# A two-pass message-passing kernel: TensorE's signals read later in the first pass, messages kept in SBUF and sums six pairs behind in the second

## The chip, the cores and the metric

The kernel runs on one core of one Trainium2 chip. The metric is the device time of one execution in microseconds (us). Below, PE is TensorE, DVE is VectorE, ACT is ScalarE, POOL is GpSimd and SP is SyncE.

## The reference

Two graph layers over 6,250 nodes of 256 features and 106,250 edges sorted by destination (`dst`):

```python
# layer 0
msg = relu(x[src] + edge_attr)
agg = segment_sum(msg, dst)
h = x + (x + agg)
f = gelu(bn1(h) @ W1.T + b1) @ W2.T + b2
x = layernorm(x + bn2(h + f))
# layer 1
h = gelu((x[src] + edge_attr) @ W1m + b1m)
agg = segment_sum(h @ W2m + b2m, dst) / max(degree, 1)
u = gelu(agg @ W1u + b1u) @ W2u + b2u
x = layernorm(x + layernorm_affine(x + u))
```

The kernel pulls `W1m` apart: `z = edge_attr @ W1m` is made for each edge, and `y = x @ W1m + b1m` for each node, so that layer 1's message is `gelu(z + y[src])`.

## The kernel before, in words

Edges are taken in 104 groups of 1,024 (`G`), a group in 4 **pairs** of 2 tiles of 128 edges; 416 pairs in all (`M`). Position `j` (0 to 3) is the pair's place in its group. Sixteen pairs are a **round** (`ROUND`), and each engine runs a loop over rounds in which all 16 pairs are written out (`rounds`, L83 and L95 in the order's rows). An engine does step `n` (pair `n` and what hangs on it) in `first_pass(i, s)` and `second_pass(i, s)`, with `n = 16 i + s`; only semaphores tie the engines.

**First pass**, step `n`. POOL gathers `x[src]` into one of 16 message slots, two indirect DMAs a pair (L564), and may do so once pair `n-16` is summed (`pair_summed`). ACT copies the edge rows to PSUM (`move_edges`, L735), DVE adds (`add_edges`, L1307), ACT takes the ReLU in place (`relu`, L739), PE multiplies by the 0/1 matrix `sel` to sum by destination (`sums`, L999) and, for the last three of a group's eight tiles, makes `z` ahead of time (`ahead`, L1024). PE tells of sums by `pair_summed` after `j` = 1 and `j` = 3. Readers of that signal: ACT's `keep_two` (L749, at `j` = 3 of the same group), `keep_third` (L755) and `copy_sums` (L782), both at `j` = 0 of the next group; DVE's `accumulate_group` (L1263, at `j` = 3 of the next group) and `selection` (L1250); POOL. The copied sums come back to PE, which turns them (`turn_group`, L989, L993, at `j` = 1). Every 242 nodes, the node layer runs in stages; `STAGES_A` says at which step after the first each stage stands: PE's `z1`, `z2`, `uT`, `x1T`, `y0` and `y1` are read two steps later, by `g`, `t`, `st`, `x1Ts` and `yr`.

**Second pass**, step `n`. POOL gathers `y[src]`, once the add of pair `n-16` is done (`added`). PE makes `z` for `j` < 3 into one of four PSUM banks (`product`, L1055; signal `z_made`), ACT puts the kept `z` for the rest (`put_z`, L765), DVE adds the gathered rows into the bank (`add_rows`, L1319), ACT takes the Gelu twice, once rounded to fp32r (`m_hi`, L774) and once in place in the bank (L775), DVE subtracts to get the rest (`low_part`, one step later, `m_lo`, L1325), and PE sums both parts four pairs behind (`sums_split`, L1072, on `act_low`). A bank is free for pair `n` when pair `n-4`'s low part is done (`act_low`). POOL's limits in the first and in the second pass:

```python
                if n >= ROUND:
                    pool.wait_ge(pair_summed, n - ROUND + 1)
...
                if n >= ROUND:
                    pool.wait_ge(added, M + n - ROUND + 1)
```

`LAST_A`, `LAST_B`, `COPIES`, `TURNS` and `ADDITIONS` place what is left near the end of each pass.

## Time and profile before

| | |
|---|---|
| median of 3 runs | 2640.73 us (2636.21 to 2643.21) |
| the profiled execution: its time | 2638.62 us |
| the profiled execution: its span | 2636.8 us |
| mean granted TensorE clock | 0.896 |
| busy: PE, DVE, ACT, POOL | 78%, 55%, 50%, 62% of the span |
| gathers (L564), both passes | 831 of 967 ns and 816 of 981 ns |
| mean DMA rate | 215 GB/s |

The first pass takes the span up to about 1,275 us, the second the rest. POOL's busy share leaves out the 0.30 us of issue between two gathers. A wait ends in a row by whoever signalled last as the profile sees it; "remote" is a signal that it can't put down to an instruction, and PE's late ones often stand so.

### The profile page before, as it was taken

What the parts mean: (1) busy time and instruction counts of PE and PEld (TensorE: products, weight loads), DVE (VectorE), ACT (ScalarE), POOL (GpSimd) and SP (SyncE); (2) the same over time, 40 slices, a digit from 0 to 9 for tenths busy, and PEclk for the clock granted to TensorE, in tenths of its full rate; (3) what the DMA queues carried; (4) which work ended last, traced back from release to release, by engine and by line L of the source; (5) the groups of instructions that cost most, each with busy time, mean ns of one, the idle gap of its engine ahead of it and who ended that gap; (6) DMA issues with size and microseconds to landing.
All of it is one profiled execution on the core that took longest, in us unless ns stands there. A gap on an engine that the chain in (4) does not pass through costs nothing.

```text
span 2636.8 us, 37413 instructions
## 1 busy us (share of the span) xinstructions
PE 2050.2 (78%) x9234; PEld 1657.4 (63%) x9234; DVE 1457.9 (55%) x3208; ACT 1307.7 (50%) x2691; POOL 1628.3 (62%) x1689
## 2 busy tenths in 40 slices
PE   4688878778787887878457888788788788787787
PEld 3566666666665665656346666666666666666666
DVE  3355554554555545555344666665666666566666
ACT  4555555555555555555233545444454454454453
POOL 6666666666666666664466656666566666666650
PEclk9889989889898998999768889888988889989997
DMA  7788888878888887886555666666566666666661
GB/s 218 249 276 267 268 262 264 273 253 278 263 263 273 265 271 262 263 272 217 155 153 171 185 179 188 184 181 179 175 183 190 182 192 184 176 190 189 176 186 46
DMA packets 347352, 566.93 MB, mean 215 GB/s; under 512 B 48104, under 2 KB 213604, under 8 KB 347284
## 3 DMA queue, kind: packets, MB, share of 16 engines
q1 hardware_dynamic: 267098, 347.29, 42.8%
q0 software_dynamic: 79824, 218.08, 26.9%
q10 hardware_dynamic: 362, 0.85, 0.1%
q14 instruction: 50, 0.41, 0.1%
q8 instruction: 18, 0.29, 0.0%
HBM read 499.54 MB, written 66.49 MB: 215 GB/s over the span
## 4 chain that ended last, share of the span: by engine, by line
PE 44%; another core or an unknown queue 17%; issue 15%; DVE 12%; ACT 7%; DVEq 3%; DMA 1%; ACTq 0%; POOL 0%; POOLq 0%
PE bank L999 13%; PE bank L1055 10%; PE bank L1024 6%; PE bank L1072 4%; DVE m_lo L1325 3%; PE bank L896 3%; PE bank L969 2%; ACT m_all L739 2%; DVE m_all L1307 1%; PE bank L948 1%; ACT bank L775 1%; PE bank L981 1%; DVE bank L1319 1%; DVEq L1269 1%
## 5 line engine op out<-in xcount | busy, mean ns | idle before, releaser
L564 POOL DMA_INDIRECT m_all<-y_scratch,src_u x831 | 803.8, 967 | 487.0 <-DVE bank L1319 251.3
L564 POOL DMA_INDIRECT m_all<-in_x,src_p x816 | 800.6, 981 | 398.9 <-issue 219.1
L999 PE MATMUL bank<-m_all,sel 128*128 128x257 f32 x1664 | 494.1, 422 | 145.7 <-ACT m_all L739 76.9
L1055 PE MATMUL bank<-w1m_sb,e_all 128*128 128x256 f32 x2076 | 582.5, 423 | 17.5 <-issue 17.5
L1319 DVE TENSOR_TENSOR bank<-bank,m_all 128x512 f32<-128x512 f32 x416 | 289.3, 696 | 446.8 <-remote 217.6
L1072 PE MATMUL bank<-m_lo,sel 128*128 128x256 f32 x831 | 285.8, 364 | 263.1 <-DVE m_lo L1325 189.0
L999 PEld LDWEIGHTS bank<-m_all,sel 128*128 128x128 f32 x1664 | 326.7, 208 | 253.4 <-issue 166.7
L1055 PEld LDWEIGHTS bank<-w1m_sb,e_all 128*128 128x128 f32 x2076 | 423.8, 216 | 80.8 <-issue 25.4
L1024 PE MATMUL bank<-w1m_sb,ez 128*128 128x256 f32 x1248 | 366.4, 421 | 116.7 <-issue 113.8
L774 ACT ACTIVATE m_hi<-bank 128x512 fp32r<-128x512 f32 x416 | 247.9, 596 | 294.8 <-DVE bank L1319 151.2
L1024 PEld LDWEIGHTS bank<-w1m_sb,ez 128*128 128x128 f32 x1248 | 256.3, 210 | 181.1 <-issue 141.7
L1072 PEld LDWEIGHTS bank<-m_lo,sel 128*128 128x128 f32 x831 | 172.2, 207 | 305.0 <-issue 197.0
L739 ACT ACTIVATE m_all<-m_all 128x512 f32<-128x512 f32 x416 | 261.9, 630 | 190.8 <-DVE m_all L1307 116.6
L1263 DVE TENSOR_TENSOR acc<-acc,bank 128x240 f32 (+1 forms) x208 | 74.9, 360 | 474.5 <-remote 273.1
L1307 DVE TENSOR_TENSOR m_all<-bank,m_all 128x512 f32<-128x512 f32 x416 | 282.4, 686 | 63.0 <-ACT bank L735 34.6
L765 ACT COPY bank<-e_all 128x256 f32<-128x256 f32 x208 | 99.1, 476 | 396.7 <-remote 215.5
L1325 DVE TENSOR_TENSOR m_lo<-bank,m_hi 128x512 fp32r<-128x512 f32 x416 | 283.4, 681 | 17.7 <-ACT bank L775 12.7
L775 ACT ACTIVATE bank<-bank 128x512 f32<-128x512 f32 x416 | 246.6, 593 | 0.0
L735 ACT COPY bank<-e_all 128x512 f32<-128x512 f32 x416 | 242.8, 584 | 0.8 <-issue 0.8
L1072 PE MATMUL bank<-m_hi,sel 128*128 128x256 f32 x831 | 233.2, 301 | 3.2 <-issue 3.2
L749 ACT COPY zc<-bank 128x512 f32<-128x512 f32 x104 | 60.8, 585 | 321.2 <-remote 194.8
L1072 PEld LDWEIGHTS bank<-m_hi,sel 128*128 128x128 f32 x831 | 174.3, 210 | 8.9 <-issue 5.5
(176 smaller groups left out, 2030.4 us busy)
## 6 DMA issues: line engine op xcount, KB each, us to landing
e_all<-in_edge SPq DMA_DIRECT2D x416, 256.0 KB
e_all<-in_edgeT SPq DMA_DIRECT2D x208, 256.0 KB
ez<-in_edgeT SPq DMA_DIRECT2D x104, 384.0 KB
z_scratch<-zc SPq DMA_DIRECT2D x104, 384.0 KB
e_all<-z_scratch SPq DMA_DIRECT2D x104, 256.0 KB
e_all<-in_edgeT SPq DMA_DIRECT2D x104, 128.0 KB
e_all<-z_scratch SPq DMA_DIRECT2D x104, 128.0 KB
m_all<-y_scratch,src_u POOLq DMA_INDIRECT x831
```

Source lines behind the costliest of these rows:

```text
L564: pool.indirect_dma_start(out=m_sb[n % ROUND][:, t, :], out_offset=None, in_=table, in_offset=bass.IndirectOffsetOnAxis(ap=sources(g, u), ...
L735: act.copy(e_bank(s)[:], e_all[:, s % ERING, :]).then_inc(e_moved, 1)
L739: act.activation(m_sb[s], m_sb[s], ACT.Relu).then_inc(act_made, 1)
L774: act.activation(hi, z, ACT.Gelu).then_inc(act_high, 1)
L775: act.activation(z, z, ACT.Gelu).then_inc(act_made, 1)
L999: return pe.matmul(psum[:, 0:D + 1], selection[:, u, :].bitcast(F32), m_all[:, slot, u % 2, 0:D + 1], start=(u == 0), stop=(u == TILES - 1 ...
L1024: pe.matmul(ahead_bank[a // 2][:, a % 2 * D:(a % 2 + 1) * D], ez_sb[q % 2][:, k, a * P:(a + 1) * P], w1m_sb[:, k, :], start=(k == 0), stop ...
L1055: last = pe.matmul(z_bank(s)[:, t * D:(t + 1) * D], eT_sb[s % ERING][:, k, t * P:(t + 1) * P], w1m_sb[:, k, :], start=(k == 0), stop=(k == ...
L1072: last = pe.matmul(bank[q % 2][:, 0:D], sel[q % 2][:, u, :], part[s % ZBANKS][:, t * D:(t + 1) * D], start=(u == 2 * j + tile_of(i, s) and ...
L1307: dve.tensor_tensor(m_sb[s], e_bank(s)[:].rearrange("p (t d) -> p t d", d=D), m_sb[s], ALU.add).then_inc(added, 1)
L1319: dve.tensor_tensor(z if in_place else m, z, m, ALU.add).then_inc(done, 1)
L1325: dve.tensor_tensor(lo, z, hi.bitcast(F32), ALU.subtract).then_inc(act_low, 1)
```

## The change

In the first pass, ACT's `keep_two` moves from `j` = 3 to `j` = 0 of the next group, `copy_sums` from `j` = 0 to `j` = 1, and `keep_third` from `j` = 0 to `j` = 2; DVE's `accumulate_group` moves one step later (`j` = 0, for the group before the last); each node stage that reads PE reads it three steps later instead of two; PE does a pair's sums ahead of its `ahead`, and the third `ahead` at `j` = 2 instead of 3; SP writes the kept `z` two steps later.

In the second pass, DVE adds into the message slot in SBUF, ACT takes both Gelus from there, `low_part` writes over the slot (`m_low` is the same memory as `m_all`, seen as fp32r), `m_hi` has 8 buffers, and PE sums six pairs behind (`LAG`). A PSUM bank is free when `added` says so. POOL may gather pair `n` once the add of pair `n-9` is done, instead of `n-16`. ACT puts `z` after the Gelu and not around it. ACT copies a group's sums at `j` = 1 instead of 0.

The parts of the diff below are, in order: constants, SBUF, POOL; ACT's `gelu`, second pass and first pass; PE's first and second pass; DVE's `low_part` and first pass.

```diff
+LAG = 6
-STAGES_A = dict(xt=-10, xc=0, h=0, f=1, z1=2, d0=1, d1=2, d2=3, g=4, z2=5, t=7, u=8, uT=9, st=11, dev0=12, dev1=13,
-                x1=14, x1T=15, xa=15, xb=16, x1Ts=17, xab=18, y0=18, y1=18, yr=20, y=22)
+STAGES_A = dict(xt=-10, xc=0, h=0, f=1, z1=2, d0=1, d1=2, d2=3, g=5, z2=6, t=9, u=10, uT=11, st=14, dev0=15, dev1=16,
+                x1=17, x1T=18, xa=18, xb=19, x1Ts=21, xab=21, y0=22, y1=22, yr=25, y=27)
...
+        with nc.sbuf_tensor("m_low", [P, ROUND, 2, D + 4], F32R) as m_low:
+            lo_sb = [m_low[:, s, :, 0:D] for s in range(ROUND)]
         m_all = sb("m_all", [P, ROUND, 2, D + 4])
...
-        m_hi, m_lo = ([sb(f"{n}{j}", [P, 2 * D], F32R) for j in range(ZBANKS)] for n in ("m_hi", "m_lo"))
+        m_hi = [sb(f"m_hi{j}", [P, 2, D], F32R) for j in range(2 * ZBANKS)]
...
-                    pool.wait_ge(added, M + n - ROUND + 1)
+                    pool.wait_ge(added, M + n - ROUND + LAG + 2)
...
-                if s % PAIRS == 3 and not (known(i) and ROUND * i + s < ZBANKS):
-                    act.wait_ge(pair_summed, M + ROUND * i + s - ZBANKS + 1)
-                z, hi = (a[:, tile_of(i, s) * D:2 * D] for a in (z_bank(s), m_hi[s % ZBANKS]))
-                act.activation(hi, z, ACT.Gelu).then_inc(act_high, 1)
-                act.activation(z, z, ACT.Gelu).then_inc(act_made, 1)
+                m, hi = (a[:, tile_of(i, s):2, :] for a in (m_sb[s], m_hi[s % (2 * ZBANKS)]))
+                act.activation(hi, m, ACT.Gelu).then_inc(act_high, 1)
+                act.activation(m, m, ACT.Gelu).then_inc(act_made, 1)
...
-                    if j == 1:
-                        put_z(i, s + 1, act_low)
                     gelu(i, s)
                     if j == 1:
-                        put_z(i, s + 2, act_low)
+                        put_z(i, s + 1, added, M)
+                        put_z(i, s + 2, added, M)
...
-                if j == 3 and (not known(i) or PER_ROUND * i + q < G - 1):
-                    keep_two(i, q)
+                    if j == 0:
+                        keep_two(*before)
+                    if j == 1:
+                        copy_sums(0, *before)
+                    if j == (0 if known(i) and h == G - 2 else 2):
+                        keep_third(*before)
...
-                    a = (0, 2, 1, None)[j] if known(i) and PER_ROUND * i + q == G - 1 else (0, 1, None, 2)[j]
+                    a = (0, 2, 1, None)[j] if known(i) and PER_ROUND * i + q == G - 1 else (0, 1, 2, None)[j]
+                    last = sums(i, s)
                     if a is not None:
-                        ahead(i, q, a)
-                    last = sums(i, s)
+                        last = ahead(i, q, a)
...
-                earlier = (i, s - 4) if s >= 4 else (i - 1, s - 4 + ROUND)
+                earlier = [(i, s - LAG) if s >= LAG else (i - 1, s - LAG + ROUND)]
...
-                    product(i, s, act_low)
+                    product(i, s, added, M)
...
-                lo, z, hi = (a[:, tile_of(i, s) * D:2 * D] for a in (m_lo[s % ZBANKS], z_bank(s), m_hi[s % ZBANKS]))
-                dve.tensor_tensor(lo, z, hi.bitcast(F32), ALU.subtract).then_inc(act_low, 1)
+                lo, m, hi = (a[:, tile_of(i, s):2, :] for a in (lo_sb[s], m_sb[s], m_hi[s % (2 * ZBANKS)]))
+                dve.tensor_tensor(lo, m, hi.bitcast(F32), ALU.subtract).then_inc(act_low, 1)
...
-                if j == 3 and (not known(i) or 0 <= PER_ROUND * before[0] + before[1] < G - PER_ROUND):
-                    accumulate_group(0, *before, KD + 1)
+                turned = (i, q - 2) if q >= 2 else (i - 1, q - 2 + PER_ROUND)
+                if j == 0 and (not known(i) or 0 <= PER_ROUND * turned[0] + turned[1] < G - PER_ROUND):
+                    accumulate_group(0, *turned, KD + 1)
```

**ACT, first pass, from the end of a group into the next** (L739 / L746 is the ReLU, L735 / L742 the edges' copy, `zc` the kept `z`, `sum_n` the copied sums). Before, from `j` = 2:

```order
L739 ACTIVATE m_all<-m_all 128x2x256 [waits added]
L735 COPY bank<-e_all 128x512 [waits added,e_in5]
L746 ISA
L748 REGISTER_ALU [waits pair_summed]
L749 COPY zc<-bank 128x512 [waits z_out0]
L738 REGISTER_ALU
L739 ACTIVATE m_all<-m_all 128x2x256 [waits added]
L735 COPY bank<-e_all 128x512 [waits added,e_in6]
L754 REGISTER_ALU
L755 COPY zc<-bank 128x256 [waits pair_summed]
L782 COPY sum_n<-bank 80x257 [waits pair_summed]
```

And with the change, from `j` = 0 of the next group:

```order
L753 ISA
L755 REGISTER_ALU [waits pair_summed]
L756 COPY zc<-bank 128x512 [waits z_out0]
L745 REGISTER_ALU
L746 ACTIVATE m_all<-m_all 128x2x256 [waits added]
L742 COPY bank<-e_all 128x512 [waits added,e_in7]
L785 REGISTER_ALU
L786 COPY sum_n<-bank 80x257 [waits pair_summed]
L745 REGISTER_ALU
L746 ACTIVATE m_all<-m_all 128x2x256 [waits added]
L739 ISA
L742 COPY bank<-e_all 128x512 [waits added,e_in0]
```

The copy of two tiles stands one pair later, and that of the sums one pair after it; the third tile's copy follows at `j` = 2.

**PE, second pass, a group's first step** (in the rounds written out ahead of the loop; `e_in0` marks the product of the pair in edge slot 0, `m_lo` / `m_low` with `m_hi` the sums of an earlier pair). Before:

```order
L1072 MATMUL bank1<-m_lo0,sel1 128x256 [waits sum_copied,sel_made,act_low]
L1072 MATMUL bank1<-m_hi0,sel1 128x256
L1072 MATMUL bank1<-m_lo0,sel1 128x256
L1072 MATMUL bank1<-m_hi0,sel1 128x256
L1055 MATMUL bank4<-w1m_sb,e_all 128x256 [waits act_low,e_in0]
L1055 MATMUL bank4<-w1m_sb,e_all 128x256 x3
L989 MATMUL bank2<-ident,sum_n1 128x80 [waits acc_done,sum_copied]
L989 MATMUL bank2<-ident,sum_n1 128x80
L1072 MATMUL bank1<-m_lo1,sel1 128x256 [waits act_low]
```

And with the change:

```order
L1081 MATMUL bank0<-m_low,sel0 128x256 [waits act_low]
L1081 MATMUL bank0<-m_hi2,sel0 128x256
L1081 MATMUL bank0<-m_low,sel0 128x256
L1081 MATMUL bank0<-m_hi2,sel0 128x256
L1063 MATMUL bank4<-w1m_sb,e_all 128x256 [waits added,e_in0]
L1063 MATMUL bank4<-w1m_sb,e_all 128x256 x3
L996 MATMUL bank2<-ident,sum_n1 128x80 [waits acc_done,sum_copied]
L996 MATMUL bank2<-ident,sum_n1 128x80
L1081 MATMUL bank0<-m_low,sel0 128x256 [waits act_low]
```

The product now waits for `added`, and the sums ahead of it are those of the pair six back, of the group before the one summed there until now.

## Rows read from the trace of the kernel before

**Rows 1.** Windows view, steady second pass: busy us (instructions) by engine, clock, DMA.

```profile
1700.00:1900.00 200.00, 162.80 (x760) 132.86 (x760) 124.88 (x273) 96.14 (x201) 124.89 (x128) 0.89 0.63 182
```

**Rows 2.** Waits view, POOL, 100 to 1225 us: total us, times, longest.

```profile
POOL m_all L564 <- issue: 205.1, 671, 1.0
POOL m_all L564 <- remote: 105.5, 56, 2.7
POOL m_all L564 <- PE bank L999: 62.4, 38, 2.4
```

**Rows 3.** Waits view, POOL, 1277 to 2563 us.

```profile
POOL m_all L564 <- DVE bank L1319: 251.3, 104, 7.7
POOL m_all L564 <- issue: 230.3, 726, 1.3
```

**Rows 4.** Timeline, POOL, first pass: start, length, engine, line, [idle before].

```profile
663.09 0.94 POOL L564 DMA_INDIRECT m_all<-in_x,src_p  x1 [1.76 <-remote]
...
672.31 0.95 POOL L564 DMA_INDIRECT m_all<-in_x,src_p  x1 [0.30 <-issue]
674.81 0.95 POOL L564 DMA_INDIRECT m_all<-in_x,src_p  x1 [1.55 <-remote]
```

**Rows 5.** Timeline, all engines, first pass, around one wait of all of them.

```profile
619.06 0.39 PE L993 MATMUL bank<-ident,sum_n 80*128 80x80 f32 x2
...
627.61 0.58 ACT L749 COPY zc<-bank 128x512 f32<-128x512 f32 x1 [5.40 <-remote]
627.71 0.41 DVE L1263 TENSOR_TENSOR acc<-acc,bank 128x240 f32 x1 [7.26 <-remote]
627.85 0.94 POOL L564 DMA_INDIRECT m_all<-in_x,src_p  x1 [2.19 <-remote]
...
628.34 2.04 PE L1024 MATMUL bank<-w1m_sb,ez 128*128 128x256 f32 x4 [4.86 <-issue]
```

**Rows 6.** Windows view of 1298 to 1324 us, and timeline rows after it.

```profile
1298.00:1324.00 26.00, 0.11 (x1) 0.00 (x0) 0.05 (x1) 0.00 (x0) 19.75 (x21) 0.55 0.39 115
...
1324.05 0.70 DVE L1319 TENSOR_TENSOR bank<-bank,m_all 128x512 f32<-128x512 f32 x1 [26.00 <-remote]
...
1340.26 0.94 POOL L564 DMA_INDIRECT m_all<-y_scratch,src_u  x1 [7.67 <-DVE bank L1319]
```

**Rows 7.** Timeline, all engines, second pass, one restart.

```profile
1923.81 0.70 DVE L1319 TENSOR_TENSOR bank<-bank,m_all 128x512 f32<-128x512 f32 x1 [3.76 <-PE bank L1055]
...
1924.42 0.68 DVE L1325 TENSOR_TENSOR m_lo<-bank,m_hi 128x512 fp32r<-128x512 f32 x1
1924.54 0.60 ACT L774 ACTIVATE m_hi<-bank 128x512 fp32r<-128x512 f32 x1
1924.78 0.94 POOL L564 DMA_INDIRECT m_all<-y_scratch,src_u  x1 [2.66 <-DVE bank L1319]
...
1925.33 0.57 PE L1072 MATMUL bank<-m_lo,sel 128*128 128x256 f32 x1 [2.55 <-DVE m_lo L1325]
```

**Rows 8.** Windows view of L564 (gathers) and of L1319 (adds) alone.

```profile
1277.00:1319.00 42.00, 31.41 (x33) 0.66 0.56 165
...
2562.00:2637.00 75.00, 10.85 (x16) 0.80 0.23 64
```

**Rows 9.** Timeline, DVE operations with two SBUF inputs, and a gather beside one.

```profile
609.92 0.82 DVE L1250 TENSOR_TENSOR sel<-iota,rel_p 128x640 fp32r<-128x640 f32 x1 [0.54 <-remote]
610.07 1.49 POOL L564 DMA_INDIRECT m_all<-in_x,src_p  x1 [2.05 <-remote]
...
628.03 0.68 DVE L1438 TENSOR_TENSOR node<-node,vr_sb 121x512 f32<-121x512 f32 x1
```

**Rows 10.** The page's groups: ACT, out of PSUM and out of SBUF.

```profile
L774 ACT ACTIVATE m_hi<-bank 128x512 fp32r<-128x512 f32 x416 | 247.9, 596 | 294.8 <-DVE bank L1319 151.2
...
L739 ACT ACTIVATE m_all<-m_all 128x512 f32<-128x512 f32 x416 | 261.9, 630 | 190.8 <-DVE m_all L1307 116.6
```

**Rows 11.** Waits view, whole span: adds that waited for a gather's landing.

```profile
DVE bank L1319 <- DMA m_all<-y_scratch,src_u: 5.7, 2, 3.3
```

More of the change, by code:

```diff
@@ L510, in node_b @@
                     rows, t = rows_of(c)[0], tiles_b(c)
-                    if c and not apart_b(c):
+                    if ending(c):
+                        sp.wait_ge(pair_summed, 2 * M - (2 * PAIRS if c == R else PAIRS))
+                    elif c and not apart_b(c):
                         sp.wait_ge(b_s, c)
@@ L796, in first_pass @@
                     keep_third(i, q)
-                before = (i, q - 1) if q else (i - 1, PER_ROUND - 1)
-                if j == 0 and (not known(i) or 0 <= PER_ROUND * before[0] + before[1] < G):
-                    if not (known(i) and i * ROUND + s == M):
-                        keep_third(*before)
+                if known(i) and i * ROUND + s == M:
                     copy_sums(0, *before)
-                    if known(i) and i * ROUND + s == M:
-                        keep_two(*before)
+                    keep_two(*before)
                 if known(i) and i == 0:
@@ L1023, in ahead @@
                 for k in range(KD):
-                    pe.matmul(ahead_bank[a // 2][:, a % 2 * D:(a % 2 + 1) * D],
-                              ez_sb[q % 2][:, k, a * P:(a + 1) * P],
-                              w1m_sb[:, k, :], start=(k == 0), stop=(k == KD - 1))
+                    last = pe.matmul(ahead_bank[a // 2][:, a % 2 * D:(a % 2 + 1) * D],
+                                     ez_sb[q % 2][:, k, a * P:(a + 1) * P],
+                                     w1m_sb[:, k, :], start=(k == 0), stop=(k == KD - 1))
+                return last
             def sums(i, s):
@@ L1070, in sums_split @@
                     u = 2 * j + t
-                    for part in (m_lo, m_hi):
-                        last = pe.matmul(bank[q % 2][:, 0:D], sel[q % 2][:, u, :], part[s % ZBANKS][:, t * D:(t + 1) * D],
-                                         start=(u == 2 * j + tile_of(i, s) and j == 0 and part is m_lo), stop=(u == TILES - 1 and part is m_hi),
+                    high = m_hi[s % (2 * ZBANKS)]
+                    for part in (lo_sb[s], high):
+                        last = pe.matmul(bank[q % 2][:, 0:D], sel[q % 2][:, u, :], part[:, t, :],
+                                         start=(u == 2 * j + tile_of(i, s) and j == 0 and part is not high), stop=(u == TILES - 1 and part is high),
                                          skip_group_check=True)
@@ L1100, in second_pass @@
                 q, j = divmod(s, PAIRS)
-                earlier = (i, s - 4) if s >= 4 else (i - 1, s - 4 + ROUND)
-                if not known(i) or 0 <= ROUND * earlier[0] + earlier[1] < M:
-                    sums_split(*earlier)
+                earlier = [(i, s - LAG) if s >= LAG else (i - 1, s - LAG + ROUND)]
+                if known(i):
+                    n = ROUND * i + s
+                    late = n - (M - ROUND)
+                    first, stop = (n - LAG + max(late, 0), n - LAG + late + 2) if late in (0, 1) else \
+                        (n - LAG, n - LAG + 1) if late < 0 else (n - PAIRS, n - PAIRS + 1)
+                    earlier = [divmod(k, ROUND) for k in range(first, stop) if 0 <= k < M]
+                for pair in earlier:
+                    sums_split(*pair)
                 if j < 3 and (not known(i) or i * ROUND + s < M):
-                    product(i, s, act_low)
+                    product(i, s, added, M)
                 before = (i, 0) if q == 3 else (i - 1, q + 1)
@@ L1308, in add_edges, with add_rows @@
                                   ).then_inc(added, 1)
-            def add_rows(i, s, in_place, done):
+            def add_rows(i, s, done):
                 q, j = divmod(s, PAIRS)
@@ L1563, in second_pass @@
                     low_part(*earlier)
-                if j == 0 and (not known(i) or PER_ROUND * i + q < G):
+                late = known(i) and i >= ROUNDS - 1
+                if j == (0 if late else 2) and (not known(i) or PER_ROUND * i + q < G):
                     selection(rel_u, G, i, q)
```

48 lines of the change are left out of this document (26 added, 22 removed).

## The prediction

> **What bounds the kernel now.** I read the windows first, then the waits of POOL, then the timeline around them. In the steady second pass no engine is full: of 200 us PE is busy 163, DVE 125, ACT 96, POOL 125 [rows 1]. But POOL's gathers stand 0.30 us of issue apart, so one costs 0.95 + 0.30 = 1.25 us, a pair 2.5 us, and a pass of 416 pairs 1,040 us. What is left of each pass is POOL's waits. In the first pass they are 105.5 + 62.4 = 168 us in 94 waits of 1.79 us, for PE's sums [rows 2]; in the second 251 us in 104 waits of 2.42 us, for DVE's adds [rows 3]. There are 104 groups: one wait a group. The timeline shows it: eight gathers begin from 663.09 to 672.31, then a wait of 1.55 us [rows 4]. 10.0 + 1.79 = 11.8 us a group, or 1,225 us for the first pass. So **POOL paces both passes: four pairs of gathers, then one wait.**
>
> What POOL waits for is not work. PE's sums that end at 619.45 tell ACT, DVE and POOL by one signal, and all three start between 627.61 and 627.85, ACT after 5.40 us of idleness and DVE after 7.26; PE itself stood for 4.86 us behind ACT's copy [rows 5]. The signal was 8 us late, and it came 2 us after POOL's gathers had paused. The extreme is at the start of the second pass: from 1298 to 1324 us PE, DVE and ACT do nothing at all, while POOL issues 21 gathers in a row; the add at 1324.05 had waited 26.00 us, and POOL ran on to its limit of 16 pairs, stood 7.67 us, and only then did the pass get going [rows 6]. I read this as: **while gathers follow one another without a pause, PE's signals are held, and they come through when POOL pauses.** It is an inference from where the releases lie; the trace has no cause for it. ACT's and DVE's own signals are read at once: POOL's gather at 1924.78 begins 0.27 us after the add of 1923.81 to 1924.51 [rows 7].
>
> If so, more room for late signals pays only where it gets more pairs out of one pause.
>
> **The change part by part, against the profiled execution's 2638.6 us (2.1 below the median).**
>
> *First pass: later readers.* While PE's signals are held, ACT and DVE stop one step later than before (at `j` = 0, for the signal of `j` = 1), so the relu and the add of one more pair are ready. But PE does not get past that step either: its sums of `j` = 0 wait for `acc_done`, which DVE's moved accumulation gives only after the held signal, its `ahead` for `keep_two`, and its turning at `j` = 1 for `copy_sums`, which reads the signal of `j` = 3. So one signal must come through in every group, as now, and a group stays at eight gathers and one wait. The node stages' third step costs nothing: they had waited for PE in few groups, and their work is the same. Bounds: nothing, and half of the 168 us, if a pause then served two groups. I take **0**, since the chain through `copy_sums` is one a group. What an engine gains in slack there is idle time of an engine that doesn't pace. SP's later write of the kept `z` leaves five steps, some 14 us, before ACT needs the buffer.
>
> *Second pass, its start.* The first 16 pairs of gathers have no wait, and 33 gathers are issued by 1319 [rows 8]. Before, POOL could go on for as many pairs as it was 16 ahead of the adds: it issued 22 pairs before it paused. Now it must wait for add `n-9` from pair 16 on, with five to eight adds done, so its first real pause comes 5 to 6 pairs earlier: 5.5 x 2.5 = **-14 us**. Bounds: 0, and -22 if the wait of 7.67 us goes too. The shorter lead costs nothing at the end: there 16 adds follow the last gather in the last 75 us [rows 8], at no quicker pace than with gathers, and now 8 will.
>
> *Second pass, steady.* A release finds PE before its sums of pair `n-4`, behind a Gelu (`gelu` of `j` = 3 reads `pair_summed`, also a PE signal): two ACT operations of 0.60, the low part of 0.68, the sums, and then the low part of the next pair before the bank is free, some 4 us to the first product's end. Now it finds PE at the product itself, which needs only the add: 0.70 us [rows 7] and four matmuls of about 1.0, so under 2 us, about when POOL's first gather of the new run is under way. Some of these first products' signals should come through with the release, and the run gets a fifth pair. PE's lead over DVE also grows from three to four pairs, so that fewer runs are cut short because a product wasn't done in time. No row shows such a run. The bounds are four pairs to a wait as now (0), and eight, POOL's whole new lead: 52 waits for 104, -126 us. I take five, near the lower end, as only the first product is early enough: 83 waits of 2.42 us, 201 for 251: **-50 us**.
>
> *The operations that change place.* The Gelus now read SBUF. ACT's relu from there takes 630 ns against 596 for the Gelu out of PSUM [rows 10]: 832 x 0.034 = 28 us more of ACT, which is busy 96 of 200 us [rows 1] and is hidden; if ACT's slack were gone it would cost all 28. The product no longer waits for ACT or for low parts. The sums six behind need nothing sooner. The add writes SBUF in place of PSUM, as L1307 does in the first pass, and costs the same.
>
> *The low part* now has both inputs in SBUF. Gathers beside such DVE operations are sometimes lengthened: 1.49 us at 610.07 beside L1250, where 0.95 is usual; and sometimes not: the one at 627.85 took 0.94 under L1438, 128 x 512 like the low part [rows 5, 9]. The bounds are 0 and 416 x 0.55 = 229 us. I take 0.02 a low part, **+8 us**, by L1438, which is nearest in shape.
>
> *The shorter lead* of 8 pairs is 20 us of gathers. Adds waited for a landing twice, 5.7 us in all [rows 11]: 0.
>
> Sum: 2638.6 - 14 - 50 + 8 = 2583; plus 2.1 to the median: **2585 us**.
>
> **The rivals.**
>
> *Same structure, no more pairs* (chance 0.17). The held signal gates both passes at one wait a group, and nothing passes early. For it: PE's chain of dependencies holds four pairs between two releases in both kernels. Then only the start and the low part count, 2640.7 - 14 + 8 = 2635, and down to 2615 with a few longer runs.
>
> *Room counts in full* (0.15). The delay is simply long, some 5 us, and has nothing to do with POOL; then slack absorbs it and the waits go. For it: the author of a late signal is PE in all rows. Against: the 26 us without any signal while gathers ran [rows 6]. Half of both passes' waits is (168 + 251) / 2 = 210 us, and with the start 2640.7 - 210 - 14 + 8 = 2425.
>
> *POOL gets slower* (0.18), the case on the other side. The low part locks the gathers' issue: 416 times 0.68 us of DVE in a pass that POOL paces. If every second one lengthens a gather as at 610.07, it is 208 x 0.55 = 114 us: 2640.7 - 64 + 114 = 2691. It outweighs the gains of 64 us from 64 / 416 = 0.15 us a low part on, two lengthened gathers in seven. Against it: 627.85.
>
> The Trainium skill (SBUF — State Buffer, section "Who interferes with whom") says that a VectorE instruction with two SBUF inputs contends with a GpSimd instruction that reads SBUF and not with one that only writes, and infers that making descriptors needs the write side. By the first half this would be the slower rival, by the inference the forecast; the two rows here go one each way.
>
> *The change doesn't do what it says*, in that a shorter lead starves the adds, is inside these: it would show as waits for `m_all`'s landing.
>
> **How the numbers follow.** The forecast has the rest, 0.50. A measurement of this kernel can tell about 0.3% (8 us) from no change. Faster: 0.50 + 0.15 + 0.07 of the first rival = 0.72. Same: the other 0.10 of that rival. Slower: 0.18. The range goes from 2480, which leaves out most of the full-room case and takes in the far bounds of both second-pass terms (2640.7 - 22 - 126 = 2493), to 2665, which takes in the first rival and the slower one where a low part costs up to 0.21 us; some 0.11 lie below and 0.09 above.
>
> **What would show it.** In the profile after: POOL's waits in the first pass still near 94 in the same stretch and 1.8 us each; in the second some 80 instead of 104, of about 2.4 us; the empty stretch after 1298 shorter by 14 us; PE's waits for the low part gone; gathers' mean in the second pass still near 967 ns. It is wrong if the first pass gets shorter by over 20 us, if runs of gathers stay at eight with the second pass unchanged, or if the gathers' mean rises above 1,050 ns.

## The result and the profile after

The changed kernel takes 0.9915 of the time before (95% interval 0.9895 to 0.9934): median 2608.34 us (2603.85 to 2615.85, 10 runs) against 2630.47 (2623.83 to 2643.21, 10 runs), so **22 us less, where 56 were forecast**. Timed again on another chip the ratio was 0.9919 (0.989 to 0.9948). The profiled execution has a span of 2615.4 us for 2636.8.

The waits view of POOL, after, from 100 to 1225 us and from 1282 to 2563 us (total us, times, longest):

```profile
POOL m_all L570 <- remote: 163.2, 86, 2.6
POOL m_all L570 <- PE bank L1006: 17.6, 10, 2.3
...
POOL m_all L570 <- issue: 231.6, 724, 2.0
POOL m_all L570 <- DVE m_all L1335: 202.1, 105, 5.7
```

The first pass is as it was: 180.8 us in 96 waits, 168 in 94 before [rows 2]. In the second the waits for adds fell from 251.3 to 202.1 us [rows 3]. That is the 50 us of the forecast, but not in its form: it had 83 waits of 2.42 us, and there are 105 of 1.92. The view of groups by line shows where the time went (busy us, mean ns, idle us before them and what ended it). Before:

```profile
L564 POOL DMA_INDIRECT m_all<-y_scratch,src_u x831 | 803.8, 967 | 487.0 <-DVE bank L1319 251.3 <-issue 230.3 <-DMA y_scratch<-m_all 5.4
```

and after:

```profile
L570 POOL DMA_INDIRECT m_all<-y_scratch,src_u x831 | 848.8, 1021 | 439.4 <-issue 231.9 <-DVE m_all L1335 202.1 <-DMA y_scratch<-m_all 5.4
```

POOL's idle time fell by 47.6 us and its gathers grew by 45.0. Between the first gather of the second pass and the end of the last one lie 1285.4 us before (1277.69 to 2563.09) and 1282.9 after (1281.97 to 2564.83): **hardly a change** (a second profile of the changed kernel has 1278.2). The time was gained behind that. Timeline of POOL and of DVE, the last gather and the last add, before:

```profile
2562.14 0.95 POOL L564 DMA_INDIRECT m_all<-y_scratch,src_u  x1 [0.30 <-issue]
...
2604.62 0.70 DVE L1319 TENSOR_TENSOR bank<-bank,m_all 128x512 f32<-128x512 f32 x1
```

and after:

```profile
2563.75 1.08 POOL L570 DMA_INDIRECT m_all<-y_scratch,src_u  x1 [0.31 <-issue]
...
2585.43 0.69 DVE L1335 TENSOR_TENSOR m_all<-bank,m_all 128x512 f32<-128x512 f32 x1
```

With 8 pairs of lead instead of 16, 8 adds less are left when the last gather is issued. From there to the end of the span it is 50.6 us for 73.7: 23.1 us less, where the spans differ by 21.3. The rest nearly cancels: -0.9 in the first pass's gathers, +5.2 between the passes, -2.5 in the second's.

The start, [rows 6] before, by the windows view after:

```profile
1298.00:1324.00 26.00, 8.68 (x36) 6.33 (x35) 5.43 (x9) 5.70 (x11) 19.81 (x21) 0.67 0.49 150
```

PE, DVE and ACT, which did nothing there, now do some work while POOL does as before, and by 1400 us 33 adds have begun, for 28 before. And a gather that starts early in a low part is longer; timeline after, POOL and DVE:

```profile
1712.76 0.68 DVE L1341 TENSOR_TENSOR m_low<-m_all,m_hi 128x512 fp32r<-128x512 f32 x1
...
1713.12 1.15 POOL L570 DMA_INDIRECT m_all<-y_scratch,src_u  x1 [2.68 <-DVE m_all L1335]
```

Counted over the whole trace, 138 of the 139 gathers that start in the first 0.4 us of a low part take over 1.05 us, 1.16 in the mean, and none of the 132 that start in the 0.6 us before one does. In the kernel before, 218 start in the first 0.4 us of a low part, and none takes over 0.96 us.

PE's waits for the low part are gone (0.5 us in two for its matmuls), as forecast; the steady windows say PE is busy as before, POOL more [rows 1]:

```profile
1700.00:1900.00 200.00, 161.26 (x790) 133.67 (x789) 128.89 (x278) 102.53 (x203) 133.97 (x131) 0.91 0.65 187
```

### The profile page after: what moved, and what is told of

It reads as the page before. It is cut to its first block, busy times and chain, and to the rows that moved or that the text cites. A ratio compares the mean times of both kernels' runs of the same rounds, so it can differ in the third digit from the quotient of the medians.

```text
span 2615.4 us, 37355 instructions
## 1 busy us (share of the span) xinstructions
PE 2043.8 (78%) x9234; PEld 1664.0 (64%) x9234; DVE 1471.5 (56%) x3208; ACT 1348.1 (52%) x2691; POOL 1658.8 (63%) x1689
## 4 chain that ended last, share of the span: by engine, by line
PE 37%; issue 19%; another core or an unknown queue 18%; DVE 16%; ACT 6%; DVEq 4%; DMA 1%; ACTq 0%; POOL 0%; POOLq 0%
PE bank L1063 10%; PE bank L1006 7%; PE bank L1081 4%; PE bank L1031 4%; DVE m_all L1323 3%; DVE sel L1266 2%; DVE m_low L1341 2%; PE bank L976 2%; PE bank L988 2%; PE bank L903 2%; DVE m_all L1335 2%; ACT m_all L779 2%; PE bank L955 2%; DVEq L1285 2%
## 5 line engine op out<-in xcount | busy, mean ns | idle before, releaser
L570 POOL DMA_INDIRECT m_all<-y_scratch,src_u x831 | 848.8, 1021 | 439.4 <-issue 231.9
L570 POOL DMA_INDIRECT m_all<-in_x,src_p x816 | 786.3, 964 | 412.5 <-issue 219.7
L778 ACT ACTIVATE m_hi<-m_all 128x512 fp32r<-128x512 f32 x416 | 262.2, 630 | 493.4 <-DVE m_all L1335 377.6
L1335 DVE TENSOR_TENSOR m_all<-bank,m_all 128x512 f32<-128x512 f32 x416 | 286.1, 688 | 388.3 <-remote 183.7
L746 ACT ACTIVATE m_all<-m_all 128x512 f32<-128x512 f32 x416 | 262.4, 631 | 198.2 <-issue 127.8
L1323 DVE TENSOR_TENSOR m_all<-bank,m_all 128x512 f32<-128x512 f32 x416 | 278.8, 684 | 46.8 <-ACT bank L742 29.3
L1081 PE MATMUL bank<-m_low,sel 128*128 128x256 f32 x831 | 277.7, 356 | 29.8 <-issue 29.1
L1031 PEld LDWEIGHTS bank<-w1m_sb,ez 128*128 128x128 f32 x1248 | 264.5, 212 | 52.0 <-issue 7.0
L1341 DVE TENSOR_TENSOR m_low<-m_all,m_hi 128x512 fp32r<-128x512 f32 x416 | 284.0, 683 | 3.3 <-ACT m_all L779 1.3
L779 ACT ACTIVATE m_all<-m_all 128x512 f32<-128x512 f32 x416 | 255.1, 613 | 0.0
L742 ACT COPY bank<-e_all 128x512 f32<-128x512 f32 x416 | 242.6, 583 | 1.2 <-issue 1.2
L1081 PEld LDWEIGHTS bank<-m_low,sel 128*128 128x128 f32 x831 | 175.0, 211 | 46.0 <-issue 34.0
L996 PE MATMUL bank<-ident,sum_n 80*128 80x80 f32 x416 | 73.1, 261 | 152.0 <-ACT sum_n L786 83.2
```

The costliest lines, as they stand in the source:

```text
L570: pool.indirect_dma_start(out=m_sb[n % ROUND][:, t, :], out_offset=None, in_=table, in_offset=bass.IndirectOffsetOnAxis(ap=sources(g, u), ...
L742: act.copy(e_bank(s)[:], e_all[:, s % ERING, :]).then_inc(e_moved, 1)
L746: act.activation(m_sb[s], m_sb[s], ACT.Relu).then_inc(act_made, 1)
L778: act.activation(hi, m, ACT.Gelu).then_inc(act_high, 1)
L779: act.activation(m, m, ACT.Gelu).then_inc(act_made, 1)
L1031: last = pe.matmul(ahead_bank[a // 2][:, a % 2 * D:(a % 2 + 1) * D], ez_sb[q % 2][:, k, a * P:(a + 1) * P], w1m_sb[:, k, :], start=(k == 0 ...
```

## The experiments

The kernels were timed in five sets, each on one chip beside its own runs of the kernel before, whose medians were 2658.6, 2631.5, 2635.5, 2647.5 and 2630.2 us. Ratios are to the kernel before. The same kernel gave 1.0001 in set 1 and 0.9956 in set 5, so **between sets a difference under 0.5% decides nothing**; within a set the intervals hold.

### Set 1: is it the lead, and do longer gathers cost time?

**The lead alone**, in the kernel before:

```diff
-                    pool.wait_ge(added, M + n - ROUND + 1)
+                    pool.wait_ge(added, M + n - ROUND + 8)
```

> The kernel before with one number changed: POOL gathers pair n of the second pass once the add of pair n-9 is done (n-16 before). Lead theory: the whole measured gain of the change (0.9915, 22 us) is the shorter lead, since in the profiles the work behind the last gather shrank from 73.7 to 50.6 us; then this kernel gains about 8 adds of 2.65 us = 21 us, ratio 0.992, and its second pass keeps runs of 8 gathers and pauses of about 0.64 us a pair. Rival (the gain is in how the pass goes on, with LAG, SBUF messages and the bank's earlier release): the lead alone gives under 5 us, or loses time as POOL pauses more often.

Measured: 0.9945 (0.9926 to 0.9964), 15 us, from one number. Its profile has 52.9 us behind the last gather, where the kernel before had 73.7. The 0.3% between it and the change is less than sets differ by, so the lead explains much of the 22 us, and how much stays open.

**Two SBUF inputs for the low part**, on top:

```diff
-                lo, z, hi = (a[:, tile_of(i, s) * D:2 * D] for a in (m_lo[s % ZBANKS], z_bank(s), m_hi[s % ZBANKS]))
-                dve.tensor_tensor(lo, z, hi.bitcast(F32), ALU.subtract).then_inc(act_low, 1)
+                m = m_sb[s][:, tile_of(i, s):2, :]
+                dve.tensor_tensor(lo, m, hi.bitcast(F32), ALU.subtract).then_inc(act_low, 1)
```

> As b_lead8, and low_part subtracts m_hi from the message slot in SBUF instead of from the PSUM bank (its values are then not those of the reference; all waits as before). Both theories: the gathers' mean in the second pass rises from about 0.97 to about 1.02 us, as in the changed kernel. Theory POOL paces: 831 x 0.05 = 40 us slower than b_lead8, the pauses unchanged. Theory residual (something else paces at 3.1 us a pair and POOL's pauses are what is left): under 8 us slower, the pauses smaller by about 40 us in sum. If the gathers stay at 0.97, it is not the second SBUF input that lengthens them.

Measured: 0.9933 (0.9914 to 0.9951). The same view of b_lead8:

```profile
L564 POOL DMA_INDIRECT m_all<-y_scratch,src_u x831 | 799.7, 962 | 501.6 <-DVE bank L1319 269.9 <-issue 226.3 <-DMA y_scratch<-m_all 5.4
```

and of b_lead8_slot:

```profile
L564 POOL DMA_INDIRECT m_all<-y_scratch,src_u x831 | 855.7, 1030 | 453.9 <-issue 234.8 <-DVE bank L1319 213.0 <-DMA y_scratch<-m_all 6.1
```

56 us more of gathers, 57 us less of waits for adds, and the same time by the ratios. (In the two profiled executions the pass is 7.6 us longer, 1303.5 us for 1295.9; the gaps of issue grew by 8.5.) This is the picture of the changed kernel, longer gathers and less waiting, made by the second SBUF input alone, without `LAG`, without the banks' early release. The runs of gathers change with it. Counting as a pause what is over 0.8 us, 84 of 102 runs in b_lead8 are of 8 gathers; in b_lead8_slot 10 of 84 are, while 61 are of 10 to 16.

**The other way round**: the changed kernel, its low part replaced by an instruction of 0.69 us with one SBUF input.

```diff
-                dve.tensor_tensor(lo, m, hi.bitcast(F32), ALU.subtract).then_inc(act_low, 1)
+                dve.bn_stats(st_low[:, s % 4, :], flat[:, tile_of(i, s) * D:2 * D].bitcast(F32)).then_inc(act_low, 1)
...
-                    for part in (lo_sb[s], high):
+                    for k, part in enumerate((high, high)):
```

> The changed kernel with low_part replaced by a statistics instruction of about the same length that reads one SBUF input and writes six numbers (left out: the low part; PE sums m_hi twice). Theory POOL paces: gathers back at 0.97 us, pauses stay at 0.50 us a pair, so 831 x 0.05 = 40 us faster than the changed kernel, ratio to before 0.976. Theory residual: gathers back at 0.97, pauses grow by as much, time within 8 us of the changed kernel, ratio 0.99.

Measured: 1.0001 (0.9988 to 1.0013), outside both expectations. Not 40 us faster, not even as fast as b_lead8 on the same chip. It came back in set 5 beside the changed kernel.

**Half the gathers** (b_lead8, second tile of each pair only):

```diff
-                gather(y_dram, lambda g, u: src_u[:, u, g:g + 1], n, tile_of(*divmod(n, ROUND)))
+                gather(y_dram, lambda g, u: src_u[:, u, g:g + 1], n, 1)
```

> As b_lead8, but in the second pass only the second tile of each pair is gathered (left out: the y rows of the first tile, old values are read), so POOL has 1.25 us a pair instead of 2.5. Theory POOL paces with PE's signals held while gathers follow one another: POOL's runs are half as long, signals come through, the pass falls to what PE allows, 2.5 us a pair or less: 416 x 0.5 = over 200 us faster. Theory of a plain delay of PE's signals that has nothing to do with POOL (mean 3 us or more): the delay stays in the trace and the pace stays between 2.9 and 3.1 us a pair.

Measured: 0.8524 (0.851 to 0.8539), 2266.2 us, 376 us below b_lead8. The windows view of this kernel (PE, PEld, DVE, ACT, POOL, clock, DMA):

```profile
1500.00:1700.00 200.00, 195.86 (x1065) 167.29 (x1065) 173.65 (x383) 132.91 (x278) 84.87 (x90) 1.00 0.69 196
```

PE is full and runs at the full granted clock (2.4 GHz), a pair takes 200 / 90 = 2.2 us. Part of the gain is that clock: PE is busy 2.18 us a pair here, and 2.47 in b_lead8 at 0.91 (474.8 us for 385 gathers). ACT's and DVE's waits from 1500 to 2100 us in b_lead8:

```profile
ACT bank L765 <- remote: 163.1, 34, 5.4
...
DVE bank L1319 <- remote: 149.2, 35, 5.2
DVE bank L1319 <- PE bank L1055: 51.8, 13, 5.2
```

and in b_lead8_one:

```profile
ACT bank L765 <- PE bank L1055: 83.6, 67, 2.5
...
DVE bank L1319 <- ACT bank L765: 25.7, 18, 1.5
...
DVE bank L1319 <- PE bank L1055: 6.7, 15, 0.5
```

The late signals, 4.8 and 4.3 us each, are gone: DVE's waits for PE's products are 0.5 us at most. A delay of PE's signals that has nothing to do with POOL would have stayed. The DMA share is higher here than before, so it was not the DMA engines' load as a whole either.

This run halves the gathers' transfers along with their issue. The timeline of b_lead8 helps to part the two. One late signal there:

```profile
1703.32 0.28 PE L1072 MATMUL bank<-m_hi,sel 128*128 128x256 f32 x1
...
1705.16 0.94 POOL L564 DMA_INDIRECT m_all<-y_scratch,src_u  x1 [0.30 <-issue]
...
1707.98 0.70 DVE L1319 TENSOR_TENSOR bank<-bank,m_all 128x512 f32<-128x512 f32 x1 [4.46 <-remote]
1708.07 0.38 ACT L765 COPY bank<-e_all 128x256 f32<-128x256 f32 x1 [4.45 <-remote]
```

PE's work ends at 1703.60. DVE and ACT go on 4.4 us later, 1.9 us after the end of POOL's last gather at 1706.10. From 1500 to 2500 us ACT and DVE wait for PE over 2.5 us 154 times, and all 154 waits end in a pause of POOL, though its pauses (over 0.7 us) are 21% of that time. Since such a signal often sets off POOL's next gather, that count alone proves little. But half of the 154 end between 1.58 and 1.89 us after POOL's last gather, and a plain delay would not keep to that. The first pass has the same: 162 such waits, 158 in a pause, half of these 1.73 to 2.01 us behind the last gather. There the gathers' own transfers still run at the end of 154 of the 162; in the second pass they have run out at 134 of the 154. So the end of the issue fits both passes, the end of the transfers only one.

### Set 2: the first pass, the lead again, and gathers set apart

**The second-pass half alone** (the changed kernel with the first pass of before).

```diff
-STAGES_A = dict(xt=-10, xc=0, h=0, f=1, z1=2, d0=1, d1=2, d2=3, g=5, z2=6, t=9, u=10, uT=11, st=14, dev0=15, dev1=16,
+STAGES_A = dict(xt=-10, xc=0, h=0, f=1, z1=2, d0=1, d1=2, d2=3, g=4, z2=5, t=7, u=8, uT=9, st=11, dev0=12, dev1=13,
...
-                    if j == 0:
-                        keep_two(*before)
+                if j == 3 and (not known(i) or PER_ROUND * i + q < G - 1):
+                    keep_two(i, q)
```

> The changed kernel with the first pass of the kernel before (its constants for the node stages, keep_two, copy_sums, keep_third, accumulate_group, ahead and the write of the kept z as they were). In the profiles the first pass's gathers took 1219.4 us after and 1220.3 us before, but 57.4 us instead of 53 lay between the passes. Theory: the first-pass part is worth nothing in the pass and costs 4 to 5 us between the passes, so this kernel is 3 to 5 us faster than the changed one, ratio 0.990. Rival (the later readers gain): slower than the changed kernel, ratio 0.994 or more.

Measured: 0.9927 (0.9903 to 0.9952), between the two expectations and as the whole change. The first half is worth nothing that shows.

**Less lead still**: `pool.wait_ge(added, M + n - 4)`.

> The kernel before with POOL gathering pair n once the add of pair n-5 is done. Lead theory: each pair of lead less takes one add of about 2.65 us off the end, so 4 fewer than b_lead8 give another 10 us (ratio 0.991 against 0.9945). Rival (the lead covers the landing of the rows and lets a run of 8 gathers form): POOL pauses more often in the middle of a group, a second pause of 1.5 us in a group is 156 us over the pass, ratio 1.04.

Measured: 0.9939 (0.9921 to 0.9957), neither the 10 us more nor a second wait a group. Its last gather ends at 2579.0 of a span of 2617.0, so 38.0 us are left behind it; but the pass of gathers is 1299.3 us (1285.4 before, on another chip), and that takes back what the end gives.

**Gathers apart**: b_lead8 with a POOL operation that has no use, on 128 x 1 elements, after every gather (0.2 us), or after every fourth (0.6 us).

```diff
+                    if table is y_dram:
+                        pool.wait_ge(padded, pads[0])
+                        pool.tensor_tensor(pad[:], eps[:, 0:1], eps[:, 1:2], ALU.add).then_inc(padded, 1)
+                        pads[0] += 1
```

> b_lead8 with a POOL operation of about 0.2 us on 128 x 1 elements after every gather of the second pass. Theory POOL paces, by a plain sum: 831 x 0.25 = 200 us slower than b_lead8, ratio 1.07. Theory residual (gathers that stand further apart let PE's signals through in between, and the pauses shrink by what the gaps cost, as in b_lead8_slot, where gathers took 56 us more and the pass 8): the pauses' 270 us shrink, under 40 us slower than b_lead8, ratio below 1.01.

```diff
+                    if table is y_dram and n % 2 and t:
+                        pool.wait_ge(padded, pads[0])
+                        pool.tensor_tensor(pad[:], eps[:, 0:1], root[:, 0:1], ALU.pow).then_inc(padded, 1)
+                        pads[0] += 1
```

> b_lead8 with a POOL operation of about 0.6 us (128 x 1 elements) after every fourth gather of the second pass: 208 x 0.65 = 135 us of POOL's time. Plain sum: 135 us slower than b_lead8, ratio 1.046. If PE's signals come through while POOL issues no gather, whatever else it does: half-way through a run of 8 the held signals are let go, the pause behind the run goes (2.56 us a group for 1.3), and the time is that of b_lead8 or up to 100 us better (ratio 0.96 to 0.995).

Measured: 0.9907 (0.9883 to 0.9932) and 0.9856 (0.9828 to 0.9884). **POOL is given 194 us and 123 us of useless work in the pass that it seems to pace, and the kernel gets no slower; with the 0.6 us breaks it gets faster.** (On the same chip b_lead4 has 0.9939. The short operation's interval overlaps with that, the longer one's does not.) Groups by line of b_lead8_pad:

```profile
L567 POOL DMA_INDIRECT m_all<-y_scratch,src_u x831 | 807.3, 971 | 261.6 <-DVE bank L1326 137.3 <-issue 108.7 <-DMA y_scratch<-m_all 5.9
...
L573 POOL TENSOR_TENSOR pad<-eps 128x1 f32<-128x1 f32 x831 | 193.8, 233 | 15.7
```

and of b_lead8_gap4:

```profile
L567 POOL DMA_INDIRECT m_all<-y_scratch,src_u x831 | 819.3, 986 | 324.2 <-issue 215.5 <-DVE bank L1326 103.4 <-DMA y_scratch<-m_all 5.4
...
L573 POOL TENSOR_TENSOR pad<-eps,root 128x1 f32<-128x1 f32 x208 | 123.3, 593 | 4.9
```

The waits for adds, 269.9 us in b_lead8 on the chip of set 1, are 137.3 and 103.4. Of ACT's and DVE's waits for PE over 2.5 us from 1500 to 2500 us, 154 in b_lead8, 84 and 71 are left, and with the 0.6 us breaks only 26 of the 71 end in a pause of over 1.2 us: the others come through in a run of gathers. On this chip b_lead8 was not run, but b_lead4, as fast as it in ratio, is 0.8% behind b_lead8_gap4.

### Set 3: the breaks with the change, longer, and in the first pass

The same edits on other kernels: 0.6 us after every fourth gather in the changed kernel (a_gap4); 0.2 us after every gather in a_low_one (a_low_one_pad); two operations of 0.6 us in place of one in b_lead8_gap4 (b_gap4_long); and b_lead8_gap4 without the condition on the table (b_gap4_both):

```diff
-                    if table is y_dram and n % 2 and t:
+                    if n % 2 and t:
```

> The changed kernel with the 0.6 us POOL operation after every fourth gather of the second pass, as in b_lead8_gap4 (0.9856). Spacing theory (PE's signals pass when POOL's gathers stand apart; the changed kernel has some of this already from its lengthened gathers): faster than the changed kernel by less than b_lead8_gap4 gained on b_lead8 (0.9 per cent), ratio 0.983 to 0.990. If the changed kernel's own parts (LAG, SBUF messages, bank release by added) add to it: 0.980 or lower. If POOL paces by a plain sum: 135 us slower, 1.04.

Measured: 0.9825 (0.9797 to 0.9853), just below what the spacing theory had, 2592.17 us for 2635.47. It is the lowest ratio of a kernel with nothing left out, and 0.9% below the changed kernel's, more than sets differ by. Its waits for adds are down to 56.8 us:

```profile
L573 POOL DMA_INDIRECT m_all<-y_scratch,src_u x831 | 851.5, 1025 | 278.3 <-issue 216.1 <-DVE m_all L1343 56.8 <-DMA y_scratch<-m_all 5.4
...
L580 POOL TENSOR_TENSOR pad<-eps,root 128x1 f32<-128x1 f32 x208 | 136.3, 655 | 4.8
```

> a_low_one (one SBUF input in place of the low part, 1.0001) with the 0.2 us POOL operation after every gather of the second pass. Spacing theory: what the changed kernel lost with the lengthened gathers comes back with gathers that are spaced in another way, ratio 0.992 or lower, 20 us faster than a_low_one although POOL does 170 us more work. Rival (a_low_one is slow for another reason, in DVE or PE): no faster than a_low_one, ratio 1.00 or more.

Measured: 0.988 (0.9857 to 0.9903), against 1.0001 and 0.9956 of a_low_one in other sets: with 831 useless operations more, 0.8% to 1.2% less time.

> b_lead8_gap4 with two such operations, about 1.5 us between the fourth and the fifth gather instead of 0.78. Spacing theory with a threshold near the first pass's pauses (1.5 us): now the held signals all come through at the gap and the second pause of each group goes: 0.96 to 0.98. If the gap of 0.78 us already let through all that it can: each further 0.75 us costs 208 x 0.75 = 156 us, less what the pauses give back, ratio above 1.00.

Measured: 1.0013 (1.0001 to 1.0024). The view of POOL's waits explains it:

```profile
POOL m_all L567 <- issue: 210.7, 768, 0.3
POOL m_all L567 <- DVE bank L1327: 6.9, 27, 0.3
```

Hardly a wait is left: this POOL truly paces, with 1324.6 us from its first to its last gather. PE's signals do come through: ACT's and DVE's waits put down to PE or to "remote" from 1500 to 2500 us, 664 us in b_lead8, are 34 here. But the ratio of the spacing theory, 0.96 to 0.98, missed, and the other one, above 1.00, held: the 1.5 us at every fourth gather cost more than the waits that they spare.

> b_lead8_gap4 with the 0.6 us operation after every fourth gather of the first pass too. Spacing theory: the first pass has pauses of 0.45 us a pair for PE's signals as well, and gains as the second did, 20 to 40 us: ratio 0.97 to 0.978. Rival (in the first pass one signal a group must come through in the pause behind eight gathers, in any case, so the gap only costs): 0 to 60 us slower than b_lead8_gap4, ratio 0.986 to 1.01.

Measured: 0.9862 (0.9842 to 0.9882), as with breaks in the second pass alone. The first pass doesn't gain; the rival there was right.

### Set 4: the prediction's own step, the first half alone, shorter and rarer breaks

```diff
-                    product(i, s, added, M)
+                    product(i, s, act_low, 0)
...
-                        put_z(i, s + 1, added, M)
-                        put_z(i, s + 2, added, M)
+                        put_z(i, s + 1, act_low, 0)
+                        put_z(i, s + 2, act_low, 0)
```

> The changed kernel with a PSUM bank released again by the low part (act_low) instead of by the add, for PE's product and ACT's put_z; all else stays changed. The prediction's step (the early release gets a fifth pair through in each wait, 50 us): back to runs of 8 gathers and 0.64 us of waits a pair, 50 us slower than the changed kernel, ratio 1.01. Spacing theory (the longer runs come from the lengthened gathers, as b_lead8_slot showed without any early release): runs of 10 to 14 stay, within 8 us of the changed kernel, ratio 0.989 to 0.995.

Measured: 0.9945 (0.9928 to 0.9963), where the prediction's step had 1.01. Waits of a_late_bank, second pass:

```profile
POOL m_all L570 <- DVE m_all L1335: 198.1, 101, 4.9
```

as in the changed kernel with its early release (202.1 in 105). The release has no part in the fall of the waits.

The first-pass half alone is the diff of the change without its second-pass parts:

```diff
-                if j == 3 and (not known(i) or PER_ROUND * i + q < G - 1):
-                    keep_two(i, q)
+                    if j == 0:
+                        keep_two(*before)
```

> The kernel before with the first-pass half of the change alone (later keep_two, copy_sums, keep_third, accumulate_group and node stages, sums ahead of ahead, later write of the kept z). The prediction's step: no time, one pause a group as before. From the profiles: the pass itself the same, 4 to 7 us more between the passes, ratio 1.0005 to 1.003. Rival (the room gains): 0.997 or lower.

Measured: 1.0001 (0.999 to 1.0011). The first half of the change moves nothing.

And breaks in the changed kernel: the 0.2 us operation at `n % 2 and t`, and the 0.6 us one at every eighth gather:

```diff
-                    if table is y_dram and n % 2 and t:
+                    if table is y_dram and n % 4 == 3 and t:
```

> The changed kernel with the 0.2 us POOL operation after every fourth gather of the second pass (a_gap4 had 0.6 us, 0.9825). If any break in the row of gathers lets the held signals through: POOL's own time is 75 us less than in a_gap4, ratio 0.975 to 0.982. If the break has to be about 0.7 us long, it works no better than the lengthened gathers alone: 0.989 to 0.993.

> The changed kernel with the 0.6 us POOL operation after every eighth gather of the second pass (a_gap4: after every fourth). If breaks work by letting signals through half-way between two pauses, one in eight gathers comes when POOL would pause anyway and gives half or less of a_gap4's gain: 0.986 to 0.991. If POOL's time is what counts, 104 fewer breaks are 65 us: 0.96 to 0.975.

Measured: 0.9974 (0.9962 to 0.9986) and 0.9937 (0.9922 to 0.9951). Both are above what was expected, and neither helps; the short break's ratio is even above a_late_bank's of the same set. POOL's waits for adds did fall, to 182.9 and 140.8 us (202.1 in the changed kernel), so less waiting of POOL is not yet less time. So it isn't so that any break does: 0.6 us of POOL work after every fourth gather does (set 3), after every eighth or 0.2 us long it gives nothing that shows. The changed kernel itself was not in this set, so whether the short break costs anything stays open.

### Set 5: the changed kernel with and without the longer gathers, on one chip

> The changed kernel itself, beside a_low_one_again. If ratios hold from one call to another: 0.9915, within 0.002. If they hang on the chip (the calls whose kernel before took 2647 and 2659 us gave the smaller gains): 0.993 to 0.998 where the kernel before is over 2640 us.

> The changed kernel with one SBUF input in the low part's place (left out: the low part; PE sums m_hi twice), on the same chip as after_again. Plain sum (lengthened gathers cost their length): 30 to 40 us faster than after_again. Residual alone (the waits take up whatever the gathers leave): within 8 us of it. Spacing theory (the lengthened gathers let PE's signals through): 8 to 25 us slower than after_again.

Measured: 0.9919 (0.989 to 0.9948) and 0.9956 (0.9936 to 0.9977). Groups by line, after_again:

```profile
L570 POOL DMA_INDIRECT m_all<-y_scratch,src_u x831 | 850.8, 1024 | 432.7 <-issue 234.8 <-DVE m_all L1335 192.5 <-DMA y_scratch<-m_all 5.4
```

and a_low_one_again:

```profile
L571 POOL DMA_INDIRECT m_all<-y_scratch,src_u x831 | 811.1, 976 | 488.5 <-DVE m_all L1336 254.3 <-issue 228.8 <-DMA y_scratch<-m_all 5.4
```

Take 40 us of lengthening away, and 62 us of waits for adds come back; the time goes up by 0.37% (10 us), about as much as the two intervals together allow by chance. The longer gathers cost nothing here; that they help is likely and not settled.

## Why the prediction was wrong

*What bounds the kernel.* Right in part. PE's signals are late while POOL's gathers follow each other: with half the gathers the late ones are gone, with breaks between the gathers the waits shrink. (The PE work that ends at 619.45 is the turning that carries the signal, not sums; the reading doesn't change.) Wrong is what I made of it: "POOL paces both passes" by a sum of gathers and waits. In the second pass the sum is not made of terms that stand by themselves. What fits the runs is that the pass goes by how soon PE's late signals get through, and that POOL's waits are what its gathers leave of that; it is argued, not shown. Only in b_gap4_long, where no wait was left, did POOL's time count in full.

*First pass: 0.* Right: 96 waits for 94. The 5.2 us more between the passes, which the later stages' last round adds, were not in the sum; in b_first's time they don't show (1.0001, with an interval of 0.1%).

*Second pass, its start: -14.* The size was right, b_lead8 alone gives 15 us, and POOL's first long pause comes behind 34 gathers for 44, five pairs earlier, as forecast. The place was described badly: the gathers end no sooner, and the time is gained at the end, where I saw nothing to gain, 8 adds less behind the last gather, 23.1 us in the profiles. At the start the pass is ahead in adds, not in gathers. I take it for one lead, seen from two sides.

*Second pass, steady: -50.* **This is the step that failed.** "The run gets a fifth pair", because the bank is released by the add, and a wait that goes is time that goes. The pass of gathers got 2.5 us shorter, not 50. With the release undone the waits were the same, 198.1 us in 101, and the time within the sets' spread (a_late_bank). The waits did fall by 49 us, close to the forecast by luck: the low part's second SBUF input does it, and b_lead8_slot shows the same fall with none of the early release, for no time. Runs of five pairs and more did come (with pauses over 0.8 us, 58 runs of 10 to 18 gathers after, 32 of 10 to 14 before), but with 32 runs of a single pair between them, for 6 before, so that the waits number 105, and not 83. Of the prediction's own signs of being wrong none was met; this count was what told.

*The low part: +8.* Mis-sized as a length, right as a time, for the wrong reason. The gathers grew by 45.0 us, 0.11 us a low part for the 0.02 I took by L1438. The row was read wrongly: the gather at 627.85 starts 0.18 us ahead of L1438 at 628.03 [rows 5, 9], and it is where a gather starts that counts. Three gathers of the trace before do start in the first 0.4 us of L1438, and took 1.13 to 1.32 us; one of them:

```profile
580.01 0.68 DVE L1438 TENSOR_TENSOR node<-node,vr_sb 121x512 f32<-121x512 f32 x1
580.19 1.32 POOL L564 DMA_INDIRECT m_all<-in_x,src_p  x1 [0.30 <-issue]
```

The Trainium skill (SBUF — State Buffer, "Who interferes with whom") has DVE's second SBUF input contend with GpSimd's reads. The trace agrees, 1.15 us for the gather at 1713.12 and a mean of 1021 ns for 967. Its inference that making descriptors needs the write side would have left these gathers alone, and they were lengthened all the same; here the measurement decides. With the lengthening at its measured 45 us and the rest of my sum kept, the forecast would have been about 2622 us (2585 and 37 more), near what was measured, and still wrong in both terms. The lengthening costs no time that shows: b_lead8_slot has 0.9933 for 0.9945, and after_again 0.9919 for the 0.9956 of a_low_one_again.

*The rivals.* "Same structure, no more pairs" is what came out, but with gathers and waits changed: 2635 down to 2615 with the start and the low part only, in the sum against the median then at hand; the ratio makes 2618 of it. "POOL gets slower" was priced right as a mechanism (it lengthens) and wrong as a cost. "Room counts in full" falls with b_lead8_one: the delay has to do with POOL.

*Not settled:* what in POOL's issue holds the signals of PE, and not those of DVE and ACT; how long a break must be (between 0.2 and 0.6 us of POOL work, after four gathers); why first-pass breaks are worth nothing; and how much of the gain of b_lead8_one is PE's clock. Nor is it shown what sets the pace of the changed kernel's second pass: from 1500 to 2500 us ACT and DVE wait for PE over 2.5 us 56 times in it, 128 times before, and the pass is as long. And the change's own gain over b_lead8, 0.3%, lies within the spread between sets.

## What to carry to other kernels

A wait that is what other work leaves over can't be added to a forecast: shorten it, and ask first what will fill it. Before counting an engine's gaps as time to be won, give the engine useless work in them; if the kernel doesn't slow down, the engine doesn't pace. When you ask whether one instruction lengthens another, go by where the second starts in the first, over all of the trace, and not by one that lies near. And where one engine runs ahead of its readers, its lead is paid once: a shorter one gave 15 us here, and cutting it from 8 pairs to 4 gave nothing more.

## What the runs showed of the hardware

- While POOL issues indirect DMAs one after another (0.95 us each, 0.30 us apart), signals of PE's matmuls reach their readers late: a wait of 26 us from 1298, and waits of 4 to 5 us all through b_lead8, which end some 1.8 us after POOL's last gather. With every second gather gone the longest wait of DVE for a product is 0.5 us (1500 to 2100 us).
- 0.6 us of other POOL work after every fourth gather left 56.8 us of POOL's waits for adds in the changed kernel (202.1 without), and a ratio of 0.9825 (0.9915). 1.5 us there, in b_lead8, left no wait and no gain; 0.2 us in the changed kernel gave 0.9974.
- A DVE subtraction of 128 x 512 with two SBUF inputs lengthens the gathers of its pass from 962 to 1030 ns in the mean; with one input in PSUM it does not. It is the gathers that start in its first 0.4 us, all 164 of them in b_lead8_slot, 1.25 us in the mean; of the 179 that start in the 0.6 us before it none is longer than 0.96 us.
- The granted TensorE clock was 1.00 (2.4 GHz) in the steady pass of b_lead8_one, with PE busy 196 of 200 us, and 0.89 in the mean in the kernel before, with 163 of 200.
